# A fused cross-attention and feed-forward kernel: the same calls on five engines in another order

### What does this kernel compute?

```python
x = x + xattn(layernorm(x), ctx)       # x: 2048 x 256, ctx: 1601 x 256, fp32
x = x + ffn(layernorm(x))

def xattn(q_in, ctx):
    q, k, v = q_in @ Wq.T + bq, ctx @ Wk.T + bk, ctx @ Wv.T + bv
    s = q @ k.T / sqrt(256)                           # 2048 x 1601
    s = where(s in the 32 largest of its row, s, -inf)
    return softmax(s) @ v @ Wo.T + bo

def ffn(x):                                           # 256 -> 1024 -> 256
    return bitlinear(gelu(bitlinear(x, w1, b1)), w2, b2)

def bitlinear(x, w, b):        # rows of x to 8 bits after rmsnorm, w to -1, 0, 1
    return act_quant(rmsnorm(x)) @ weight_quant(w).T + b
```

### What was edited?

The lists of calls of TensorE, the DMA queue of SyncE, GpSimd, ScalarE and VectorE are put in another order. No call is added, removed or altered, and no tile, buffer or semaphore is changed. Some 500 lines move by one to a few places; parts of it, by engine:

```diff
@@ TensorE, head
             project_keys(0, 0)
+            project_keys(0, 1)
             fold_value_bias()
-            project_keys(0, 1)
             project_keys(1, 0)
             fold_values()
...
             scores(0, 0)
-            scores(0, 1)
             project_keys(3, 0)
             project_keys(3, 1)
+            scores(0, 1)
+            scores(0, 2)
             project_values(0)
-            project_values(1)
-            scores(0, 2)
-            weight_mean()
             scores(0, 3)
-            turn_queries(1)
             scores(1, 0)
             scores(1, 1)
+            turn_queries(1)
+            project_values(1)
@@ SyncE, head
             load_context(0)
+            load_x(0)
             load_context(1)
-            load_x(0)
@@ GpSimd, head and first tiles
             spread_value_bias()
-            join_biases()
             normalise_scale(0)
             normalise(0, 0)
             normalise(0, 1)
+            join_biases()
...
             add_bias(0, 0)
+            keep_residual(0, 0)
             add_bias(0, 1)
-            residual(3)
-            normalise_scale(4)
             add_bias(1, 0)
             add_bias(1, 1)
+            normalise_scale(4)
@@ ScalarE, head
             take_keys(2, 1)
-            sum_weights(0)
             copy_scores(0, 0)
-            sum_weights(1)
             take_keys(3, 0)
             copy_scores(0, 1)
-            take_values(0)
             take_keys(3, 1)
             copy_scores(0, 2)
+            sum_weights(0)
             copy_scores(0, 3)
+            take_values(0)
+            copy_scores(1, 0)
+            sum_weights(1)
@@ VectorE, tiles 1 and 3
             mean_and_spread(1)
             drop_8(3, 1)
-            centred_max(0)
             centre(1)
+            centred_max(1)
+            candidates(4, 0, 0)
+            best_8(3, 2)
...
@@ VectorE, tiles 11 and 13
-            candidates(14, 1, 0)
-            negate_largest(13)
-            best_8(13, 2)
-            leave_weights(12, 1)
-            centre(11)
-            drop_8(13, 2)
-            centred_max(11)
-            best_8(13, 3)
+            best_8(13, 2)
+            moments(11)
+            drop_8(13, 2)
+            leave_weights(12, 0)
+            mean_and_spread(11)
+            best_8(13, 3)
+            centre(11)
+            leave_weights(12, 1)
```

More of the change, by code:

```diff
@@ L1099, in _ @@
             dequant_1(1)
+            dequant_2(0)
             keep_residual(0, 1)
+            residual(5)
             add_bias(2, 0)
             add_bias(2, 1)
-            normalise(4, 1)
-            dequant_2(0)
             add_bias(3, 0)
+            split_queries(4)
             add_bias(3, 1)
-            split_queries(4)
+            keep_residual(1, 0)
+            residual(6)
             normalise_scale(5)
-            residual(5)
+            normalise(5, 0)
+            keep_residual(1, 1)
+            keep_residual(2, 0)
             scales_2(1)
-            dequant_2(1)
-            normalise(5, 0)
+            normalise(5, 1)
+            residual(7)
             scales_1(2)
@@ L2057, in _ @@
             candidates(0, 2, 1)
-            weight_means()
             candidates(0, 3, 0)
-            leave_values(1)
             candidates(0, 3, 1)
+            best_8(0, 0)
             candidates(1, 0, 0)
             candidates(1, 0, 1)
-            ln1_stats(2)
-            best_8(0, 0)
             drop_8(0, 0)
             best_8(0, 1)
+            ln1_stats(2)
             drop_8(0, 1)
+            candidates(1, 1, 0)
+            candidates(1, 1, 1)
+            leave_values(0)
+            negate_largest(0)
@@ L2069, in _ @@
+            leave_values(1)
             best_8(0, 2)
             drop_8(0, 2)
-            candidates(1, 1, 0)
             best_8(0, 3)
-            candidates(1, 1, 1)
-            negate_largest(0)
-            count(0)
             candidates(1, 2, 0)
-            leave_values(2)
             candidates(1, 2, 1)
             candidates(1, 3, 0)
+            count(0)
+            leave_values(2)
+            weight_means()
+            leave_values(3)
             candidates(1, 3, 1)
             best_8(1, 0)
+            negate_largest(1)
@@ L2082, in _ @@
             drop_8(1, 0)
             largest_count(0)
-            leave_values(3)
+            weigh(0)
             best_8(1, 1)
+            release(0)
             drop_8(1, 1)
-            weigh(0)
             best_8(1, 2)
-            release(0)
-            ln1_stats(3)
+            drop_8(1, 2)
             candidates(2, 0, 0)
-            drop_8(1, 2)
             candidates(2, 0, 1)
             best_8(1, 3)
+            count(1)
             candidates(2, 1, 0)
-            negate_largest(1)
@@ L2097, in _ @@
-            count(1)
+            candidates(2, 1, 1)
             leave_weights(0, 0)
-            leave_weights(0, 1)
-            candidates(2, 1, 1)
             candidates(2, 2, 0)
-            largest_count(1)
-            weigh(1)
-            release(1)
             candidates(2, 2, 1)
             candidates(2, 3, 0)
+            leave_weights(0, 1)
+            largest_count(1)
             candidates(2, 3, 1)
+            weigh(1)
             best_8(2, 0)
+            release(1)
             drop_8(2, 0)
+            ln1_stats(3)
@@ L2110, in _ @@
             candidates(3, 0, 0)
+            negate_largest(2)
+            best_8(2, 1)
+            drop_8(2, 1)
+            leave_weights(1, 0)
             candidates(3, 0, 1)
-            best_8(2, 1)
-            leave_weights(1, 0)
-            drop_8(2, 1)
             best_8(2, 2)
-            negate_largest(2)
-            candidates(3, 1, 0)
+            leave_weights(1, 1)
             drop_8(2, 2)
             best_8(2, 3)
-            leave_weights(1, 1)
+            count(2)
+            candidates(3, 1, 0)
@@ L2121, in _ @@
             invert_sum(0)
-            count(2)
-            weigh(2)
-            attended(0)
-            largest_count(2)
             candidates(3, 1, 1)
             candidates(3, 2, 0)
+            candidates(3, 2, 1)
+            attended(0)
+            weigh(2)
+            moments(0)
+            largest_count(2)
+            mean_and_spread(0)
+            candidates(3, 3, 0)
             release(2)
-            moments(0)
-            candidates(3, 2, 1)
-            candidates(3, 3, 0)
+            invert_sum(1)
@@ L2132, in _ @@
             candidates(3, 3, 1)
+            attended(1)
             best_8(3, 0)
[L2134 to L2135 removed]
+            drop_8(3, 0)
             centre(0)
[L2137 to L2138 removed]
             leave_weights(2, 0)
             moments(1)
+            centred_max(0)
             best_8(3, 1)
[L2142 to L2143 removed]
             mean_and_spread(1)
             drop_8(3, 1)
[L2146 removed]
@@ L2147, in _ @@
             centre(1)
+            centred_max(1)
+            candidates(4, 0, 0)
+            best_8(3, 2)
+            candidates(4, 0, 1)
+            negate_largest(3)
             leave_weights(2, 1)
-            best_8(3, 2)
             drop_8(3, 2)
-            centred_max(1)
-            candidates(4, 0, 1)
+            best_8(3, 3)
             candidates(4, 1, 0)
-            best_8(3, 3)
             count(3)
             candidates(4, 1, 1)
+            candidates(4, 2, 0)
             weigh(3)
+            candidates(4, 2, 1)
@@ L2158, in _ @@
             largest_count(3)
             invert_sum(2)
-            candidates(4, 2, 0)
-            candidates(4, 2, 1)
+            candidates(4, 3, 0)
             attended(2)
             release(3)
-            candidates(4, 3, 0)
+            candidates(4, 3, 1)
+            moments(2)
+            best_8(4, 0)
+            candidates(5, 0, 0)
+            drop_8(4, 0)
+            candidates(5, 0, 1)
+            leave_weights(3, 0)
+            best_8(4, 1)
+            leave_weights(3, 1)
@@ L2165, in _ @@
             ln1_stats(4)
-            moments(2)
-            candidates(4, 3, 1)
-            best_8(4, 0)
-            leave_weights(3, 0)
+            drop_8(4, 1)
             mean_and_spread(2)
-            drop_8(4, 0)
-            best_8(4, 1)
-            candidates(5, 0, 0)
-            drop_8(4, 1)
-            candidates(5, 0, 1)
-            leave_weights(3, 1)
             best_8(4, 2)
+            candidates(5, 1, 0)
+            drop_8(4, 2)
+            best_8(4, 3)
             centre(2)
-            negate_largest(4)
@@ L2180, in _ @@
-            drop_8(4, 2)
+            count(4)
             gelu_max(0)
-            centred_max(2)
-            best_8(4, 3)
-            count(4)
-            candidates(5, 1, 0)
             candidates(5, 1, 1)
             candidates(5, 2, 0)
+            centred_max(2)
+            negate_largest(4)
             candidates(5, 2, 1)
+            largest_count(4)
             candidates(5, 3, 0)
@@ L2192, in _ @@
             best_8(5, 0)
-            largest_count(4)
+            weigh(4)
```

(305 more changed lines are left out.)

590 lines of the change are left out of this document (283 added, 307 removed).

### What does the profiler show before the change?

How to read it: one execution, slowest core, us unless ns; L and a number is a source line. 1 busy time by engine, 2 the same in 40 slices (tenths; PEclk the granted TensorE clock), 3 DMA queues, 4 the chain that set the end, 5 groups by cost and what they waited for, 6 DMA issues and landing times.

```text
span 257.9 us, 5663 instructions
## 1 busy us (share of the span) xinstructions
PE 249.1 (97%) x1632; PEld 225.6 (87%) x1641; DVE 236.4 (92%) x1016; ACT 213.6 (83%) x322; POOL 148.3 (57%) x231
## 2 busy tenths in 40 slices
PE   8999999999999999999999999999999999899975
PEld 8899999999989988999988988998898879778854
DVE  3765899999999999999999989999999999989995
ACT  2579465864549999999999989999998899799691
POOL 3366272204679537868976799187355589342712
PEclk9999999999999999999999999999999999999999
DMA  6992102000200003040180205003003133033011
GB/s 207 327 330 83 64 3 61 5 0 22 62 8 15 1 3 61 22 85 20 20 146 0 71 14 104 22 3 81 4 12 72 41 84 43 3 94 85 7 41 62
DMA packets 25456, 15.40 MB, mean 60 GB/s; under 512 B 16272, under 2 KB 24464, under 8 KB 25424
## 3 DMA queue, kind: packets, MB, share of 16 engines
q1 hardware_dynamic: 24864, 14.24, 21.0%
q0 software_dynamic: 272, 0.79, 1.3%
q10 hardware_dynamic: 288, 0.00, 0.1%
HBM read 9.77 MB, written 2.10 MB: 46 GB/s over the span
## 4 chain that ended last, share of the span: by engine, by line
PE 57%; DVE 29%; issue 5%; DMA 4%; ACT 2%; SPq 1%; DVEq 1%; ACTq 0%
PE score L265 16%; DVE cand L1777 9%; PE bank L414 7%; PE bank L273 7%; PE bank L265 7%; DVE pT_low L1762 3%; PE bank L409 3%; PE bank L410 3%; PE bank L411 3%; DVE e_all L1810 3%; PE bank L469 3%; DMA wo_T<-in_L_xattn_Wo 3%; PE bank L445 2%; DVE g_max L1998 2%; DVE best L1787 2%
## 5 line engine op out<-in xcount | busy, mean ns | idle before, releaser
L1777 DVE MAX8 cand<-s_sb 128x8 f32<-128x50 f32 (+1 forms) x512 | 65.0, 201 | 5.0 <-ACT s_sb L1255 3.5
L265 PE MATMUL score<-k_high,q_low 128*128 128x400 f32 (+1 forms) x128 | 49.4, 386 | 0.0
L265 PE MATMUL score<-k_high,q_high 128*128 128x400 f32 (+1 forms) x128 | 44.1, 345 | 0.0
L265 PE MATMUL score<-k_low,q_high 128*128 128x400 f32 (+1 forms) x128 | 44.1, 345 | 0.0
L1255 ACT ACTIVATE s_sb<-score 128x400 f32<-128x400 f32 x64 | 31.5, 508 | 12.7 <-PE score L265 7.7
L414 PE MATMUL bank<-vo,pT 128*128 128x257 f32 (+1 forms) x160 | 38.9, 381 | 0.1
L409 PE MATMUL bank<-vo_high,pT_low 128*128 128x258 f32 x128 | 38.2, 298 | 0.0
L1032 POOL TENSOR_TENSOR g<-g,b_bc 128x512 f32<-128x512 f32 x24 | 30.7, 1295 | 11.6 <-ACT g L1336 11.6
L410 PE MATMUL bank<-vo_low,pT_high 128*128 128x258 f32 x128 | 36.2, 283 | 0.0
L411 PE MATMUL bank<-vo_high,pT_high 128*128 128x258 f32 x128 | 36.1, 282 | 0.0
L414 PEld LDWEIGHTS bank<-vo,pT 128*128 128x128 f32 (+1 forms) x160 | 28.6, 190 | 4.1 <-ACT pT L1311 0.8
(11 more groups left out here) (173 smaller groups left out, 627.5 us busy)
## 6 DMA issues: line engine op xcount, KB each, us to landing
x_in<-in_x SPq DMA_DIRECT2D x16, 128.0 KB, 2.5
w_sb<-in_L_ffn_w SPq DMA_DIRECT2D x2, 1024.0 KB, 10.5
x_res<-in_x SPq DMA_DIRECT2D x16, 128.0 KB, 2.3
out<-o_sb SPq DMA_DIRECT2D x16, 128.0 KB, 2.0
ctx_sb<-in_ctx SPq DMA_DIRECT2D x3, 400.0 KB, 7.0
b_bc<-in_L_ffn_b POOLq DMA_DIRECT2D x1, 512.0 KB, 3.8
ctx_sb<-in_ctx SPq DMA_DIRECT2D x1, 401.0 KB, 7.8
w_q<-in_L_xattn_Wq SPq DMA_DIRECT2D x1, 256.0 KB, 3.1
```

Source lines behind the costliest of these rows:

```text
L265: ins = pe.matmul(out, a, b, start=(i == 0), stop=(i == len(steps) - 1))
L1777: ins = dve.max(cand[:, t % 2, k:CAND:PIECES], s_sb[:, t % 2, k * PIECE:end])
```

### How fast was the old version?

| what | value |
|---|---|
| median of 3 runs | 260.4 us |
| the profiled execution: time, span in the profile | 260.87 us, 257.9 us |
| busy in the span: TensorE, VectorE, ScalarE, GpSimd | 249.1, 236.4, 213.6, 148.3 us |
| granted clock of TensorE, mean | 1.00 |
| VectorE busy in 0 to 13 and 13 to 26 us | 6.91, 7.99 us |
| VectorE busy in 26 to 40 and 40 to 60 us | 12.78, 19.42 us |
| VectorE busy in 220 to 240 and 248 to 258 us | 19.07, 7.01 us |
| centrings (L1885, VectorE): count, shortest, median, longest, sum | 16, 331 ns, 356 ns, 1570 ns, 9.8 us |
| TensorE idle before the product with the output weights (L365), at 11.18 us | 0.63 us |
| bias sums (L1032, GpSimd): count, mean, sum | 24, 1295 ns, 30.7 us |

### What happened to the run time?

Change in run time: -1.3%.

The new order takes 257.31 us, median of 8 runs (256.36 to 259.45), against 260.51 us before (8 runs): a ratio of 0.9871, 95% interval 0.9842 to 0.9900, or 3.2 us less. The profiled execution took 259.45 us, the longest of the eight: the sixteen products at its start took longer, and all that follows began later. So the two traces are compared from the first product with the keys on, not from the span's start.

The account below looks back on a forecast made before the run. The prediction took VectorE's own rows to set the pace in the steady part, with TensorE also full. Its terms: 260.4 - 1.8 (centrings) - 0.6 (head) = 258.0 us, between 255.3 and 261.0 us 8 times in 10.

Parts of the forecast that it names:

- Bounded by VectorE: Steady part: VectorE busy 39.58 of 40 us, TensorE's rows 39.48; shortening VectorE's own rows is what counts.
- Centrings clear of GpSimd: VectorE's 128x256 centrings get other neighbours than GpSimd bias sums; two thirds of 2.7 us counted, 1.8 us gained.
- the three pieces: Long centrings on the chain of waits, 1.49, 1.15 and 1.13 us; at 0.36 each they would give back 2.7 us.
- The head, 0.6 us: Second key projection of the first chunk fills TensorE's 0.6 us gap ahead of the product needing the output weights.
- the term that was set to nothing: Scores ahead of value projections bring VectorE first candidates sooner; priced at nothing, as TensorE has the same work after.
- The way to the other side: Moved calls make one more wait between TensorE and VectorE, centrings' gain spent elsewhere: about 262.5 us; slower by over 0.5%: 0.17.

### Why was the prediction right in its sum and wrong in its terms?

The forecast was 258.0 us, 2.4 us less; measured were 257.3 us, 3.2 us less. Both causes that it named are real, and neither has the size that it gave. That the sum comes near is partly luck: the head gave twice its price, two of the three centrings counted gave nothing in the old order, and a wait that no term held gave some of the rest. In what follows the masking of a tile is VectorE's masking of its exponentials, once for each of the sixteen tiles, and traces are counted from the first key product.

**The main cause.** VectorE loses less time at the two ends of the kernel: it gets its first scores sooner, and in the last tiles its centrings stand clear of GpSimd's long instructions and a wait for a transfer is gone. The new order of the first 47 us, alone with the old order behind it, takes 259.2 us, 1.3 us less (95% interval 0.5 to 2.0). The new order from tile 11 on, alone behind the old order, takes 258.7 us, 1.8 us less (0.7 to 2.3). Together that is 3.1 of the 3.2 us, though the two were not run together with the old order between; within these intervals the stretch between adds nothing that can be told from zero. The new order without its head took 259.3 us, no better than the new end alone; in its trace a centring of 2.05 us and a count of 1.53 us ran into GpSimd. The traces agree: 1.4 us are won by the masking of tile 11 with the new head alone, 1.8 in the whole new order, and the way from there to the end is 1.5 us shorter both in the new order and with the new end alone.

**Bounded by VectorE: right for time that was added, in part for time that was saved.** With nine extra reductions ahead of four centrings, VectorE was busy for 4.4 us more and the new order lost 4.3 us. In the trace part of that is a second price: TensorE sat idle for 2.0 us behind VectorE, and soon after its granted clock was half, the lower of its two levels, for some 3 us. The five of the ten runs with a mean clock of 1.00 lost 3.6 us by their median. What was saved did not always count, as the early centrings show.

**Centrings clear of GpSimd, 1.8 us: the mechanism right, the places wrong.** The prediction took three long centrings from the chain of waits and counted two thirds of what they could give. The traces show the mechanism: six of the sixteen centrings before took 0.59 to 1.57 us, and each of the six started inside a GpSimd instruction on 256 columns or more and ended 0.15 us after it; clear of such an instruction a centring takes 0.34. With the old order unchanged and GpSimd made to wait for the centrings of tiles 10 and 12 only, these fell by 1.7 us and the kernel by 1.4 us (0.3 to 2.2), to 259.05 us. This is about what the new order wins from tile 11 on, where the same two centrings fell by 1.35 us with the new end alone. But the centrings are not the whole of it. In the kernel with the two waits the GpSimd instructions that had waited held up VectorE's count of its candidates behind each centring (0.94 and 0.95 us for 0.47), so that VectorE was busy for only 0.8 us less between the maskings of tiles 11 and 15. The other 0.6 us of the 1.3 us by which this stretch got shorter is a wait for the transfer of the counts, 0.56 us before and 0.66 us with the new head alone, which is gone in this kernel and in the new order; no term of the prediction held it as a gain. One of the two centrings was not among the three pieces: the chain passed by it with 0.07 us, and has 0.82 us with no visible cause just behind.

The other two pieces, the centrings of tiles 1 and 2, were worth nothing in the old order: with GpSimd waiting for all four centrings the kernel took 260.24 us, as long as before, and the way from the masking of tile 2 to that of tile 4 was 1.0 us longer. VectorE reached the masking of tile 3 a microsecond sooner, GpSimd's quantisation then waited for that masking (2.04 us for 0.48), and TensorE for the quantisation. In the new order their time counts for more: with 2.6 us more of VectorE work between the maskings of tiles 2 and 4, 1.8 us were lost. But VectorE also sits idle for 2.2 us of that stretch in the new order, and for 0.2 us before, so part of what these centrings give back is lost there as well.

The Trainium skill states a rule that fits both halves, on its page "SBUF — State Buffer", section "Who interferes with whom": VectorE and GpSimd share a pair of ports as an exclusive lock, the one that comes second waits, and on VectorE's side it is taken by `tensor_scalar` in its two-port mode and, against a GpSimd instruction that reads SBUF, by instructions with two inputs in SBUF. By that rule the traces agree in both directions: the centring of tile 2 took 1.24 us behind a bias sum, and the quantisation 2.04 us behind a masking with two inputs in SBUF. No run here shows which mode the centring runs in, and a GpSimd instruction of 0.70 us on two columns did not hold one up (0.35 us); there the measurement decides.

**The head, 0.6 us: wrong by the term that was set to nothing.** The prediction counted the gap before the product with the output weights (0.63 us), and priced the earlier candidates of VectorE at nothing, as TensorE had the same work to do after. The gap did close. The new order with extra reductions, whose first key product came at 9.47 us (9.21 before), has no idle time ahead of that product; before and there:

```profile
11.18 1.13 PE L365 MATMUL bank<-wo_T,bv_bc 128*128 128x256 f32 x4 [0.63 <-DMA wo_T<-in_L_xattn_Wo]
...
11.74 1.03 PE L366 MATMUL bank<-wo_T,bv_bc 128*128 128x256 f32 x4
```

But the head is worth 1.3 us. With it VectorE was busy for 4.9 of the 6 us from 10.8 to 16.8 us after the first key product, where it was 3.5, and idle for 5.0 us up to the masking of tile 0, where it was 7.1; this masking started 2.6 us sooner. The gap is at most 0.6 of that. How the 1.3 us that last to the end divide between the two, and which of the moved calls of the head make them, wasn't tried.

**The way to the other side did not come about, and its price was misread.** The prediction took one more wait like the chain's 3.23 us behind the transfer of the counts to give about 262.5 us (its terms, 260.4 less 0.6 and one wait of 3.2, add up to 263.0). Those 3.23 us are the length of the transfer; VectorE worked through most of them and waited for 0.56 us. New waits did appear (from the masking of tile 15 to the end it is 1.0 us longer than before, and 1.1 us of it is a wait of VectorE for TensorE), but they don't outweigh the gains.

### What carries over to other kernels?

Clearing one engine's stall pays only where the engine that is freed sets the pace and where what it runs into next is clear too: the same repair gave 1.4 us at two places, and with two more places it gave nothing in all. Look also at what the held-back instruction meets next: here half of the saving went into the instruction that followed. A wait of some 0.6 to 0.8 us on the engine with time to spare, so that a short instruction goes ahead of a long one, bought here about as much as a new order of the whole end (1.4 and 1.8 us, with intervals that overlap). A piece of the chain of waits is not the price of a wait: of 3.23 us on it VectorE lost 0.56. And when a reordered head feeds the pacing engine sooner, price that lead by running the head alone: most of it may be spent by the next tile, but 1.3 of 2.6 us stayed.

### What did the runs show of the hardware?

A centring that is held up ends 0.15 us after the GpSimd instruction that holds it, in all six cases before, from 0.59 to 1.57 us long. Not every GpSimd instruction holds one up. One on two columns, 0.70 us long, stands in the trace after from 179.18 us, and a centring that starts inside it takes its usual time:

```profile
179.18 0.70 POOL L1051 TENSOR_TENSOR row<-row,minus_half 128x2 f32<-128x2 f32 x1
...
179.28 0.35 DVE L1885 TENSOR_SCALAR cen<-x,ln_mv 128x256 f32<-128x256 f32 x1
```

One on 2048 columns made a centring of 0.34 us last 2.05 us, in the kernel with the old head and the new order behind it. A `count` with two inputs in SBUF is held up as well: 0.94 us for 0.47 beside a GpSimd difference of 1.27 us on 512 columns. And in the new order with extra VectorE reductions, TensorE's idle 1.99 us were followed by a granted clock of 0.62 and 0.52 of full speed in the two stretches of 2 us from 224 us on: in this trace a wait on another engine was paid twice.
